# Order of the score products and place of the value products in a four-engine attention loop

## The chip, the cores and the metric

One core of one Trainium2 chip runs the whole program. The metric is device time in microseconds (us), the median of several runs. The engines are TensorE (PE; its weight loads are shown apart as PEld), VectorE (DVE), ScalarE (ACT), GpSimd (POOL) and SyncE (SP). Each works through its own instructions in order and waits for the others on semaphores.

## The reference

Two transformer layers on x of 2 x 1024 x 128, all float32. Layer 0 is attention with 32 query heads of 64 over 16 key and value heads, with ALiBi slopes and a causal mask, then a gated feed-forward. Layer 1 is attention with 16 heads and a causal mask, then a mixture of 8 experts. The change touches the attention loop, which both layers share. Cut to what matters:

```python
q, k, v = split(layernorm(x) @ W_qkv)           # heads of 64
scores = einsum('bhqd,bhkd->bhqk', q, k) / 8 + slope[h] * (k_pos - q_pos)
scores = where(k_pos <= q_pos, scores, -inf)
attn = softmax(scores)
x = x + einsum('bhqk,bhkd->bhqd', attn, v) @ W_out
```

Layer 1 has no slopes and adds a bias after W_out.

## The kernel before, in words

**Units, tiles, steps.** A *unit* is a pair of heads (0 and 1) of one batch entry. Layer 0 has 32 units, layer 1 has 16. A unit has 8 *tiles* t = 0 to 7 of 128 queries. One loop step s works on tile t = s % 8 of unit s // 8, and the causal mask makes tile t need (t + 1) * 128 keys. Tiles 0 to 3 have one chunk of up to 512 keys, tiles 4 to 7 have a second chunk of 128 to 512 keys (`chunks`, L288).

**The stages of a tile.** TensorE makes the scores of both heads (`scores`, L430; L445). q and k are kept as a rounded high part and a low rest, so a score is the sum of three products, qh·kh, qh·kl and ql·kh, which build up in the same place of PSUM. Head 0 uses rows 0 to 63 of TensorE, head 1 rows 64 to 127, so that two products of different heads can run at once. VectorE adds the position bias and takes the row maximum, head 0 and then head 1, in one reduction each (`most`, L575; L585). ScalarE takes the exponential and its row sum (`exp`, L528). VectorE makes the reciprocal (`recip`, L605), GpSimd multiplies by it (L398). Three steps later (LAG = 3) TensorE transposes the result into a ring of three PSUM banks, TP0, TP1 and PJ (`turn`, L449; L461), and ScalarE and VectorE move the two halves of the queries to SBUF, as a_PT (`move`, L537 and L596). TensorE multiplies these with the values into the bank O (`values`, L476).

**Groups.** Four query tiles make one group q for the values. The even, *narrow* group (tiles 0 to 3) has 4 key tiles, the odd, *wide* group (tiles 4 to 7) has 8. Key tiles 0 to 4 of a wide group are 512 columns wide, 5, 6 and 7 are 384, 256 and 128. `values_due` (L291) says at which step which key tiles are multiplied: the narrow group in tiles 7 and 1 of the running unit, the wide group in tiles 3, 4, 5 and 6 of the next unit, two key tiles in each. When a group is done ScalarE copies O to SBUF (L562), and a later step multiplies that with W_out (`out`, L489).

**The order on TensorE** is written out by hand at the end of `tensor`. In each step: the turn of chunk 0 of tile s - 3, the scores of tile s, the turn of chunk 1 of tile s - 3, the output product, the projections of q and k of a coming chunk (L425 to L427), the values. So in tile 5: turn, scores, values; in tile 7: turn, scores, second turn (of tile 4), values.

**Signals around the scores.** Before the first product of a chunk, each head waits until VectorE has read that head's scores of the step before (`maxed`, L443), because both steps use the same PSUM. TensorE's queue is in order, so a wait of head 1 also holds back the products of head 0 behind it. The products are issued by chunk, then by part, then by head: h0, h1, h0, h1, and so on. After the last one the step signals `scored` once (L447), and VectorE waits for it before head 0's reduction (L579).

Of the kernel before, what the change touches and what calls it, by code (L numbers as in the profile page):

```python
# [19 lines left out]
D = 64  # L20
# [39 lines left out]
def wait(eng, sem, value):  # L60

    if isinstance(value, int) and value <= 0:
        return
    eng.wait_ge(sem, value)
# [3 lines left out]
class Norm:  # L68
# [121 lines left out]
    def tensor(self, pe, steps=range(NT // LANES)):  # L190
        nc = self.core.nc
        for g in steps:
            pe.wait_ge(self.xn_ready, g + 1)
            if g >= 2:
                pe.wait_ge(self.rounded if self.exact else self.split, g - 1)
            for n in range(LANES):
                last = nc.tensor.transpose(self.core.TP[g % 2][:, n * P:(n + 1) * P],  # L197
                                           self.xn[:, g * LANES + n, :], self.core.ident[:])
            last.then_inc(self.turned, 1)
# [3 lines left out]
class Attention:  # L203
# [87 lines left out]
    def values_due(self, s):  # L291

        e = s - LAG - 4
        q, part = e // 4, e % 4
        if not 0 <= q < self.n // 4 or (q % 2 == 0 and part % 2):
            return None, ()
        return q, (2 * part, 2 * part + 1) if q % 2 else (part, part + 1)

    def outed(self, s):
        for late in (7, 9):  # L300
# [108 lines left out]
    def tensor(self, pe):  # L409
        nc, core, n = self.core.nc, self.core, self.n  # L410

        def project(u, m):
            p, b, k = u // BATCH, u % BATCH, (u // BATCH) % 2
            part, half = 1 - m % 2, m // 2
            tok = slice(b * SEQ + half * 512, b * SEQ + (half + 1) * 512)
            if m == 0:
                wait(pe, self.w_ready, p + 1)
            if half == 0:
                wait(pe, self.split_lo, self.split_count(u, m) - 2 + 1)
            elif u > 0:  # L420
                wait(pe, self.maxed, 2 * (QT * u - 1) + m % 2 + 1)
            else:
                wait(pe, self.split_lo, self.split_count(u, m) - 2 + 1)
            out = core.S[m % 2][:, 512:1024]
            nc.tensor.matmul(out, self.w_hi[k][:, part, :], self.xh[:, tok], start=True, stop=False)  # L425
            nc.tensor.matmul(out, self.w_lo[k][:, part, :], self.xh[:, tok], start=False, stop=False)
            nc.tensor.matmul(out, self.w_hi[k][:, part, :], self.xl[:, tok], start=False, stop=True)\  # L427
                .then_inc(self.projects, 1)

        def scores(s):  # L430
            u, t = s // QT, s % QT
            if t % 4 == 0:
                wait(pe, self.split_lo, self.split_count(u, 1 if t == 0 else 3) + 1)
            for c in self.chunks(s):
                if t == 4 and c == 1 and u + 1 < self.units:
                    wait(pe, self.split_lo, self.split_count(u + 1, 1) + 1)
                k0, k1 = c * 512, min((c + 1) * 512, (t + 1) * P)
                kh, kl = self.split_of(u, 2 * c)
                qh, ql = (q[:, t % 4 * P:(t % 4 + 1) * P] for q in self.split_of(u, 1 + 2 * (t // 4)))
                for i, (q, k) in enumerate(((qh, kh), (qh, kl), (ql, kh))):  # L440
                    for h in range(2):
                        if i == 0:
                            wait(pe, self.maxed, 2 * (s - 1) + h + 1)  # L443
                        rows = slice(h * D, (h + 1) * D)
                        mm = nc.tensor.matmul(core.S[h][:, k0:k1], q[rows, :], k[rows, 0:k1 - k0],  # L445
                                              start=(i == 0), stop=(i == 2))
            mm.then_inc(self.scored, 1)  # L447

        def turn(e, c):  # L449


            rs = [self.fill["turn", e, c, half] for half in range(2)]
            tiles = range(4 * c, min(4 * c + 4, e % QT + 1))
            for h in range(2):
                wait(pe, self.normed, 2 * e + h + 1)
                for k in tiles:
                    for half in range(2):
                        if h == 0 and k == tiles[0]:
                            self.wait_emptied(pe, rs[half] - 3)
                        rows, col = slice(half * D, (half + 1) * D), (h * len(tiles) + k - tiles[0]) * D  # L460
                        mm = nc.tensor.transpose(self.bank(rs[half])[:, col:col + D],  # L461
                                                 self.prob[h][e % 4][rows, k * P:(k + 1) * P], core.ident[rows, rows])
                        if h == 1 and k == tiles[-1]:
                            mm.then_inc(self.filled, 1)

        def values(q, k):
            u, g = q // 2, q % 2
            p, b = u // BATCH, u % BATCH
            if k == 0:
                for half in range(2):  # L470
                    self.wait_emptied(pe, self.last_turn(4 * q + 3, half))
                wait(pe, self.o_copied, q)
            lo = max(0, k - 4 * g) * P
            for h in range(2):
                j = p if self.nq == 2 else 2 * p + h
                mm = nc.tensor.matmul(core.O[h * D:(h + 1) * D, lo:512], self.V[:, b * QT + k, j * D:(j + 1) * D],  # L476
                                      self.PT[g][:, h, k, lo:512], start=(k == 0), stop=(k == 4 * g + 3))
            if k == 4 * g + 3:
                mm.then_inc(self.valued, 1)

        def out(q):
            p = q // 2 // BATCH
            wait(pe, self.o_copied, q + 1)
            if q % 4 == 0:
                wait(pe, self.w_o_loaded[p % 2], 16 * (p // 2 + 1))
            r = self.fill["out", q]
            self.wait_emptied(pe, r - 3)
            for k in range(4):
                mm = nc.tensor.matmul(self.bank(r)[:, k * C:(k + 1) * C], self.o_sb[q % 2][:, k * P:(k + 1) * P],  # L489
                                      self.w_o[p % 2][:], start=True, stop=True)  # L490
            mm.then_inc(self.filled, 1)

        for m in range(2):
            project(0, m)
        for s in self.steps():
            e = s - LAG
            turns = self.chunks(e)
            if 0 in turns:
                turn(e, 0)
            if s < n:  # L500
                scores(s)
            if 1 in turns:
                turn(e, 1)
            if (q := self.outed(s)) is not None:
                out(q)
            for pj in self.projected(s):
                project(*pj)
            q, tiles = self.values_due(s)
            for k in tiles:
                values(q, k)  # L510
# [55 lines left out]
    def vector(self, dve):  # L566
        nc, core, n = self.core.nc, self.core, self.n
# [7 lines left out]
        def most(s, h):  # L575
            t, p = s % QT, s // (BATCH * QT)
            nk = (t + 1) * P
            if h == 0:
                wait(dve, self.scored, s + 1)  # L579
            if s >= 4:  # L580
                wait(dve, self.filled, self.last_turn(s - 4, 1) + 1)
            if s >= 4:
                wait(dve, self.exped, 2 * (s - 4) + h + 1)
            slope = float(self.slopes[2 * p + h]) if self.alibi else 1.0
            nc.vector.tensor_tensor_reduce(  # L585
                out=self.prob[h][s % 4][:, 0:nk], in0=core.S[h][:, 0:nk], in1=self.rel[:, SEQ - nk:SEQ],
                scale=-slope / 8, scalar=3e38, op0=ALU.add, op1=ALU.min,
                accum_out=self.neg_max[:, h, s % 4:s % 4 + 1]).then_inc(self.maxed, 1)
# [30 lines left out]
        for s in self.steps():  # L619
            for pj in self.projected(s - 1)[:1]:  # L620
                project(*pj)
            if 0 <= s - 2 < n:
                recip(s - 2)
            turns = self.chunks(s - LAG)
            if 0 in turns:
                move(s - LAG, 0)
            if s < n:
                most(s, 0)
                most(s, 1)
            if 1 in turns:  # L630
                move(s - LAG, 1)
            if (q := self.outed(s)) is not None:
                add(q)
            for pj in self.projected(s - 1)[1:]:
                project(*pj)
# [530 lines left out]
```

## Time and profile before

| what | value |
|---|---|
| median of 3 runs | 1588.3 us (1584.54 to 1594.88) |
| the profiled execution, its own time | 1587.68 us |
| its span, first to last instruction | 1585.8 us |
| mean granted TensorE clock | 0.976 |

How to read it: the profile is of one execution. Busy time is the time in which an engine has an instruction running; for TensorE the ends of products are modelled, and the starts are what to go by. A timeline lists instructions in order of their start, and merges neighbours of one kind ("x8"); a float32 product appears as two instructions. In brackets stands the idle time of the engine before an instruction and what ended it.

### The profile page before, as it was taken

To read this page: it belongs to the slowest core of one execution; us is meant where nothing else is said; L and a number is where in the kernel's file an instruction comes from. 1 tells how busy PE (TensorE), PEld (TensorE's weight loads), DVE (VectorE), ACT (ScalarE), POOL (GpSimd) and SP (SyncE) were. 2 spreads that over 40 slices of the span, in tenths; PEclk is the share of its full clock that TensorE was granted. 3 is DMA by queue.
4 is the path that set the end of the run, shared out by engine and by line. 5 is a ranking of instruction groups with operands and counts; after the bars stand their busy time and mean duration, and the time that the engine had idled before them with its cause. 6 is when DMAs were issued, how large, how long until landed. Compare 5 with 4: busy or idle time off the path is not lost. (4 is left out here: it accounts for less than half of the span.)

```text
span 1585.8 us, 39035 instructions
## 1 busy us (share of the span) xinstructions
PE 1456.6 (92%) x14462; PEld 956.5 (60%) x14462; DVE 1136.3 (72%) x3007; ACT 1091.9 (69%) x2610; POOL 617.1 (39%) x868
## 2 busy tenths in 40 slices
PE   5899999999999999999999996877999999999993
PEld 4566666666666666666666664555666666666652
DVE  5677777777777777777777775356777777777763
ACT  4777777777777777777777775246777777777753
POOL 2344444444444444444444432013444444444430
PEclk9999999999999999999999998979999999999995
DMA  1000000000000000000000000000000000000000
GB/s 50 5 2 7 7 2 7 7 1 7 7 2 7 7 7 2 7 7 2 7 7 1 4 2 16 7 17 5 1 7 7 2 6 7 2 7 3 1 2 28
DMA packets 19440, 10.99 MB, mean 7 GB/s; under 512 B 7849, under 2 KB 18994, under 8 KB 19250
## 3 DMA queue, kind: packets, MB, share of 16 engines
q1 hardware_dynamic: 19250, 8.47, 2.0%
q8 instruction: 118, 1.93, 0.5%
q14 instruction: 72, 0.59, 0.1%
HBM read 7.41 MB, written 1.05 MB: 5 GB/s over the span
## 5 line engine op out<-in xcount | busy, mean ns | idle before, releaser
L398 POOL TENSOR_SCALAR a_prob<-a_prob,a_recip 128x128 f32<-128x128 f32 (+7 forms) x768 | 567.5, 752 | 846.9 <-DVE a_recip L605 846.9
L528 ACT ACTIVATE a_prob<-a_prob,a_neg_max 128x128 f32<-128x128 f32 (+7 forms) x768 | 593.3, 773 | 167.0 <-DVE a_neg_max L585 160.9
L585 DVE CUSTOM_DVE_ANT_0 a_prob<-scores,a_rel 128x128 f32<-128x128 f32 (+7 forms) x768 | 550.0, 754 | 139.8 <-PE scores L445 134.1
L476 PE MATMUL O<-a_PT,a_V 128*64 128x512 f32 (+3 forms) x2304 | 433.8, 498 | 0.0
L461 PE MATMUL TP<-ident,a_prob 64*128 64x64 f32 x4616 | 367.6, 231 | 14.1 <-ACT a_PT L537 7.9
L461 PEld LDWEIGHTS TP<-ident,a_prob 64*128 64x128 f32 x4616 | 278.7, 138 | 162.9 <-issue 121.5
L445 PE MATMUL scores<-a_Kh,a_Qh 64*128 64x512 f32 (+3 forms) x1152 | 277.2, 391 | 30.0 <-DVE a_neg_max L585 27.1
L596 DVE COPY a_PT<-TP 128x512 f32<-128x512 f32 (+3 forms) x384 | 211.4, 551 | 61.6 <-PE TP L461 61.6
L537 ACT ACTIVATE a_PT<-TP 128x512 f32<-128x512 f32 (+3 forms) x385 | 188.5, 490 | 96.0 <-PE TP L461 51.8
L461 PE MATMUL PJ<-ident,a_prob 64*128 64x64 f32 x2296 | 237.5, 231 | 8.6 <-ACT a_PT L537 3.9
L476 PEld LDWEIGHTS O<-a_PT,a_V 128*64 128x64 f32 x2304 | 140.2, 136 | 171.4 <-issue 124.5
L445 PE MATMUL scores<-a_Kl,a_Qh 64*128 64x512 f32 (+3 forms) x1152 | 236.4, 349 | 0.0
L461 PEld LDWEIGHTS PJ<-ident,a_prob 64*128 64x128 f32 x2296 | 180.1, 138 | 82.8 <-issue 59.3
L445 PE MATMUL scores<-a_Kh,a_Ql 64*128 64x512 f32 (+3 forms) x1152 | 228.8, 344 | 0.0
L445 PEld LDWEIGHTS scores<-a_Kh,a_Qh 64*128 64x128 f32 x1152 | 139.9, 190 | 61.5 <-DVE a_neg_max L585 44.8
L528 ACT ACTIVATION_READ_ACCUMULATOR a_prob<-a_prob,a_neg_max 128x1 f32 x768 | 147.2, 192 | 0.0
L445 PEld LDWEIGHTS scores<-a_Kh,a_Ql 64*128 64x128 f32 x1152 | 133.4, 185 | 12.1
L445 PEld LDWEIGHTS scores<-a_Kl,a_Qh 64*128 64x128 f32 x1152 | 129.7, 186 | 8.2
L596 DVE COPY a_PT<-PJ 128x384 f32<-128x384 f32 (+2 forms) x192 | 106.0, 552 | 31.2 <-PE PJ L461 31.2
L537 ACT ACTIVATE a_PT<-PJ 128x512 f32<-128x512 f32 (+3 forms) x191 | 93.1, 488 | 46.9 <-PE TP L461 40.4
L572 DVE TENSOR_TENSOR a_Kl<-scores,a_Kh 128x512 fp32r<-128x512 f32 x96 | 66.4, 692 | 66.6 <-ACT a_Kh L519 66.6
L519 ACT ACTIVATE a_Kh<-scores 128x512 fp32r<-128x512 f32 x96 | 57.4, 598 | 58.5 <-PE scores L427 58.4
(137 smaller groups left out, 1376.8 us busy)
## 6 DMA issues: line engine op xcount, KB each, us to landing
x<-L_attn_inputs SPq DMA_DIRECT2D x4, 256.0 KB, 4.3
a_raw<-L_attn_W_qkv SPq DMA_DIRECT2D x16, 64.0 KB, 2.0
a_raw<-L_attn_W_qkv SPq DMA_DIRECT2D x32, 32.0 KB, 1.9
a_w_o<-L_attn_W_out SPq DMA_DIRECT2D x16, 64.0 KB, 1.8
out<-x SPq DMA_DIRECT2D x1, 1024.0 KB, 6.0
a_wv<-L_attn_W_qkv SPq DMA_DIRECT2D x1, 512.0 KB, 6.2
a_wv<-L_attn_Wv SPq DMA_DIRECT2D x1, 512.0 KB, 3.7
a_raw<-L_attn_Wq SPq DMA_DIRECT2D x8, 64.0 KB, 2.2
```

Source lines behind the costliest of these rows:

```text
L398: nc.gpsimd.tensor_scalar(p, p, self.recip[:, h, e % 4:e % 4 + 1], 0.0, ALU.mult, ALU.add)\
L445: mm = nc.tensor.matmul(core.S[h][:, k0:k1], q[rows, :], k[rows, 0:k1 - k0], start=(i == 0), stop=(i == 2))
L461: mm = nc.tensor.transpose(self.bank(rs[half])[:, col:col + D], self.prob[h][e % 4][rows, k * P:(k + 1) * P], core.ident[rows, rows])
L476: mm = nc.tensor.matmul(core.O[h * D:(h + 1) * D, lo:512], self.V[:, b * QT + k, j * D:(j + 1) * D], self.PT[g][:, h, k, lo:512], start=(k ...
L519: nc.scalar.activation(self.split_of(u, m)[0][:], core.S[m % 2][:, 512:1024], ACT.Copy)\
L528: nc.scalar.activation(p[:, 0:nk], p[:, 0:nk], ACT.Exp, bias=self.neg_max[:, h, e % 4:e % 4 + 1], scale=-1.0, accum_out=self.row_sum[:, h, ...
L537: nc.scalar.activation(self.PT[t // 4][:, :, 4 * c:4 * c + nk, q0:q0 + D], self.bank(r)[:, 0:2 * nk * D].rearrange("p (h k q) -> p h k q", ...
L572: nc.vector.tensor_tensor(lo[:], core.S[m % 2][:, 512:1024], hi[:].bitcast(F32), ALU.subtract)\
L585: nc.vector.tensor_tensor_reduce(out=self.prob[h][s % 4][:, 0:nk], in0=core.S[h][:, 0:nk], in1=self.rel[:, SEQ - nk:SEQ], scale=-slope / 8 ...
L596: nc.vector.tensor_copy(self.PT[t // 4][:, :, 4 * c:4 * c + nk, q0:q0 + D], self.bank(r)[:, 0:2 * nk * D].rearrange("p (h k q) -> p h k q" ...
```

## The change

`values_due` gives a wide group's eight key tiles out in another way: tiles 0 and 1 in tile 3 (as before), 2 in tile 4, 3 and 4 in tile 5, and 5, 6 and 7 in tile 6 (before: 2 and 3, 4 and 5, 6 and 7). The narrow group stays.

`scores` first lists a step's products (by chunk, then by part) and then issues them with a `lead`: in tiles 5, 6 and 7 head 1 is three products behind head 0, so that head 0 issues three alone, then three pairs follow, then head 1 issues three alone. In tiles 0 to 4 the lead is 0 and the order is the one of before. Each head signals `scored` after its own last product, two signals a step in place of one, and VectorE waits before each head's reduction for that head's signal. The waits for `maxed` stand before the same products as before.

```diff
@@ values_due
-        return q, (2 * part, 2 * part + 1) if q % 2 else (part, part + 1)
+        return q, (range(0, 2), range(2, 3), range(3, 5), range(5, 8))[part] if q % 2 else (part, part + 1)
@@ scores
+            products = []
             for c in self.chunks(s):
-                if t == 4 and c == 1 and u + 1 < self.units:
-                    wait(pe, self.split_lo, self.split_count(u + 1, 1) + 1)
                 k0, k1 = c * 512, min((c + 1) * 512, (t + 1) * P)
                 kh, kl = self.split_of(u, 2 * c)
                 qh, ql = (q[:, t % 4 * P:(t % 4 + 1) * P] for q in self.split_of(u, 1 + 2 * (t // 4)))
-                for i, (q, k) in enumerate(((qh, kh), (qh, kl), (ql, kh))):
-                    for h in range(2):
-                        if i == 0:
-                            wait(pe, self.maxed, 2 * (s - 1) + h + 1)
-                        rows = slice(h * D, (h + 1) * D)
-                        mm = nc.tensor.matmul(core.S[h][:, k0:k1], q[rows, :], k[rows, 0:k1 - k0],
-                                              start=(i == 0), stop=(i == 2))
-            mm.then_inc(self.scored, 1)
+                products += [(c, i, q, k, k0, k1) for i, (q, k) in enumerate(((qh, kh), (qh, kl), (ql, kh)))]
+            lead = 3 if t >= 5 else 0
+            for j in range(len(products) + lead):
+                for h in range(2):
+                    i = j - lead * h
+                    if not 0 <= i < len(products):
+                        continue
+                    c, part, q, k, k0, k1 = products[i]
+                    if part == 0:
+                        wait(pe, self.maxed, 2 * (s - 1) + h + 1)
+                        if t == 4 and c == 1 and h == 0 and u + 1 < self.units:
+                            wait(pe, self.split_lo, self.split_count(u + 1, 1) + 1)
+                    rows = slice(h * D, (h + 1) * D)
+                    mm = nc.tensor.matmul(core.S[h][:, k0:k1], q[rows, :], k[rows, 0:k1 - k0],
+                                          start=(part == 0), stop=(part == 2))
+                    if i == len(products) - 1:
+                        mm.then_inc(self.scored, 1)
@@ most
-            if h == 0:
-                wait(dve, self.scored, s + 1)
+            wait(dve, self.scored, 2 * s + h + 1)
```

## Rows read from the trace of the kernel before

**Rows 1.** The page's part 1: busy time, share of the span, instructions

```profile
PE 1456.6 (92%) x14462; PEld 956.5 (60%) x14462; DVE 1136.3 (72%) x3007; ACT 1091.9 (69%) x2610; POOL 617.1 (39%) x868
```

**Rows 2.** Windows: bounds, length, then busy time of PE, PEld, DVE, ACT, POOL, granted clock

```profile
500.00:700.00 200.00, 194.04 (x2037) 126.20 (x2037) 152.78 (x406) 147.09 (x350) 88.15 (x128) 1.00 0.02 5
602.22:630.94 28.72, 27.87 (x294) 18.13 (x292) 21.85 (x59) 21.16 (x50) 12.61 (x19) 1.00 0.01 1
```

**Rows 3.** Timeline of PE, tiles 4 to 6: start, length, engine, line, operation

```profile
603.65 1.94 PE L476 MATMUL O<-a_PT,a_V 128*64 128x512 f32 x8
605.52 0.27 PE L461 MATMUL PJ<-ident,a_prob 64*128 64x64 f32 x1
...
605.91 0.48 PE L445 MATMUL scores<-a_Kh,a_Qh 64*128 64x512 f32 x2
...
607.13 1.72 PE L476 MATMUL O<-a_PT,a_V 128*64 128x512 f32 x8
608.79 0.27 PE L461 MATMUL TP<-ident,a_prob 64*128 64x64 f32 x1
...
609.31 0.48 PE L445 MATMUL scores<-a_Kh,a_Qh 64*128 64x512 f32 x2
609.62 0.39 PE L445 MATMUL scores<-a_Kl,a_Qh 64*128 64x512 f32 x2
609.85 0.40 PE L445 MATMUL scores<-a_Kh,a_Ql 64*128 64x512 f32 x2
...
610.71 0.87 PE L476 MATMUL O<-a_PT,a_V 128*64 128x256 f32 x8
611.51 0.71 PE L461 MATMUL TP<-ident,a_prob 64*128 64x64 f32 x16
```

**Rows 4.** Timeline of PE, tile 7, to the next unit's first turn

```profile
612.03 0.48 PE L445 MATMUL scores<-a_Kh,a_Qh 64*128 64x512 f32 x1
612.99 0.50 PE L445 MATMUL scores<-a_Kh,a_Qh 64*128 64x512 f32 x1 [0.48 <-DVE a_neg_max L585]
...
614.26 0.28 PE L461 MATMUL PJ<-ident,a_prob 64*128 64x64 f32 x2
614.48 0.28 PE L461 MATMUL TP<-ident,a_prob 64*128 64x64 f32 x2
614.69 1.72 PE L476 MATMUL O<-a_PT,a_V 128*64 128x512 f32 x8
616.35 0.27 PE L461 MATMUL TP<-ident,a_prob 64*128 64x64 f32 x1
```

**Rows 5.** Timeline of DVE: end of tile 6's head 1, start of tile 7's head 0

```profile
612.85 0.08 DVE L585 DVE_READ_ACCUMULATOR2_ANT a_neg_max<- 128x1 f32 x1
...
614.68 1.23 DVE L585 CUSTOM_DVE_ANT_0 a_prob<-scores,a_rel 128x1024 f32<-128x1024 f32 x1 [1.08 <-PE scores L445]
```

**Rows 6.** Timeline, tile 0: projections on all 128 rows, and a weight load

```profile
619.60 0.40 PE L427 MATMUL scores<-a_xl,a_w_hi 128*128 128x512 f32 x1
619.60 0.19 PEld L425 LDWEIGHTS scores<-a_xh,a_w_hi 128*128 128x128 f32 x1
619.83 0.40 PE L425 MATMUL scores<-a_xh,a_w_hi 128*128 128x512 f32 x1
```

**Rows 7.** Timelines of PE and ACT, tile 1: first turn, ACT's move, second turn

```profile
620.62 0.72 PE L461 MATMUL TP<-ident,a_prob 64*128 64x64 f32 x16
...
621.37 0.60 ACT L537 ACTIVATE a_PT<-TP 128x512 f32<-128x512 f32 x1 [0.74 <-PE TP L461]
...
622.02 0.27 PE L461 MATMUL TP<-ident,a_prob 64*128 64x64 f32 x1 [0.22 <-ACT a_PT L537]
```

**Rows 8.** Timeline of ACT, tile 6: the wide group's O copied

```profile
613.00 0.58 ACT L562 ACTIVATE a_o_sb<-O 128x512 f32<-128x512 f32 x1
```

**Rows 9.** Waits, whole span: who waited for whom, us in total, times, longest

```profile
PEld TP L461 <- ACT a_PT L537: 30.4, 97, 0.8
...
PEld PJ L461 <- ACT a_PT L537: 15.0, 47, 0.8
```

## The prediction

> **What bounds the kernel now.** I read the busy shares first: TensorE is busy 92% of the span, no other engine over 72% [rows 1]. A share is only an average, so next came the windows. Over 200 us in the middle TensorE is busy 194.04 us, and in one unit (from the first transpose of tile 4 to that of the next unit's tile 4) 27.87 of 28.72 us, with a granted clock of 1.00, the 2.4 GHz level [rows 2]. Both attention loops together run 48 such units (32 and 16), so a change of 0.1 us in a unit is worth 4.8 us.
>
> Then the order of TensorE's work in that unit. From the value products of tile 4 at 603.65 to the transposes of tile 7 at 611.51 each group starts where the one before ends, and no row carries an idle time: values 603.65, turn 605.52, scores 605.91, values 607.13, turn 608.79, scores 609.31, values 610.71, turn 611.51 [rows 3]. VectorE and ScalarE are the ones that wait there. So in tiles 4 to 6 TensorE sets the pace, and whatever is added to it there is added to the unit. The one large hole is in tile 7: head 0's first product starts at 612.03, the next one only at 612.99, behind head 1's maximum of tile 6 [rows 4], which VectorE writes by 612.93 (612.85 + 0.08) [rows 5].
>
> **What a slot costs.** Two heads' products use the two halves of TensorE's rows and run side by side: at tile 6 a pair of 512 columns starts 0.23 us after the pair before (609.62 to 609.85), and the first pair behind the transposes takes 0.31 (609.31 to 609.62) [rows 3]. A single product of 512 columns takes as long as a pair: in tile 7 head 1 is one slot behind, its last product starts with the PJ transposes at 614.26 (those use head 0's half), and the transposes that need its half begin at 614.48, 0.22 later [rows 4]. The projections, one product at a time on all rows, also stand 0.23 apart (619.60 to 619.83) [rows 6]. So a slot with one head in it saves nothing.
>
> **The lead of three, tiles 5 to 7.** Before, the six products of each head fill six slots. After, there are nine: three with head 0 alone, three with both (head 0's second chunk beside head 1's first, which is 512 wide and sets the slot), three with head 1 alone. In each of the three tiles that adds three slots of 512 columns, 3 x 0.23 = 0.69 us; the narrower second chunk costs what it did.
> - Tile 5: scores 607.13 - 605.91 = 1.22 before, 1.91 after.
> - Tile 6: 610.71 - 609.31 = 1.40 before, 2.09 after [rows 3].
> - Tile 7: before, from 612.03 to the transposes on head 1's half at 614.48, 2.45 us, of which 0.31 + 5 x 0.23 = 1.46 is work and 0.99 the wait (with the one-slot skew that it causes) [rows 4]. After, 1.46 + 0.69 = 2.15 if the wait goes.
>
> **The moved value products.** Tiles 4, 5 and 6 give 1.87, 1.66 and 0.80 us to them now [rows 3]. A tile of 512 columns is half of 1.87, 0.93; the one of 384 then 1.66 - 0.93 = 0.73; those of 256 and 128 together 0.80. After: 0.93 (one tile) in 4, 1.87 (two of 512) in 5, 0.73 + 0.80 = 1.53 in 6. The sum stays 4.33; the move costs nothing by itself. It gives VectorE time: tiles 5 and 6 start earlier against what follows.
>
> **Does the wait of tile 7 go?** I carry the unit forward from 603.65. Tile 5's transposes start at 604.58, scores 604.97 to 606.88, values to 608.75; tile 6's transposes (0.52) to 609.27, scores to 611.36, values to 612.89; tile 7's transposes to 613.41, 1.38 later than 612.03. Tile 6's scores start as before (609.27 against 609.31), and head 0's last product starts 0.31 + 4 x 0.23 = 1.23 later, close to when the last pair starts now, so both maxima come within 0.1 us of 612.93, say 613.0. Head 1's first product in tile 7 comes three slots in, at 613.41 + 0.77 = 614.18. It has over 1 us to spare; the wait goes, and would be gone with no lead at all. So tile 7 takes 2.15 in place of 2.45, and at the narrow group's values TensorE is 1.38 - 0.30 = 1.08 us behind the old unit: 3 x 0.69 - 0.99 = 1.08.
>
> **Is it given back later?** VectorE starts head 0's reduction of tile 7 0.4 us behind that head's last product (614.64), near 615.07 against 614.68 [rows 5], and with two of 1.23 us is done near 617.5. The scores of the next tile 0, which wait for it, now begin at 616.35 + 1.08 + 0.52 = 617.95 (616.35 is the turn's start in [rows 4]). No wait, but nothing won: in tiles 0 to 2 the second turn waits until ScalarE has emptied the bank that the first turn filled. In tile 1 ScalarE stands idle 0.74 us for that fill, starts at 621.37, 0.75 after the turn's first transpose at 620.62, and lets TensorE on at 622.02, 1.40 after it [rows 7]. That distance runs from TensorE's own turn, so a later TensorE moves it along whole. ScalarE's copy of O in tile 6 (at 613.00 now, [rows 8]) must wait for the wide group's last product, near 613.1; it comes 0.1 us later at most, and the bank that its successor empties is wanted past 615.5.
>
> **Costed at nothing.** The second signal of a step: the transposes behind the last product of tile 7, which signals, start beside it with no gap [rows 4]. The extra wait of VectorE before head 1's reduction: up to tile 4 head 1's last product starts beside head 0's, so it finds its signal there; in tiles 5 to 7 that signal comes some 0.7 us after head 0's, inside head 0's reduction (1.23 us in tile 7, [rows 5]). Nothing is queued behind it that TensorE lacks. No trace row shows the wait; between 0 and one 0.08 us read of the accumulator [rows 5] a step, I take 0, as VectorE has 1.08 us idle before that reduction. No DMA and no other queue is touched.
>
> **The sum.** 46 units pay 1.08 us; the first unit of each loop has no wide group beside it and more room on TensorE, so I count those two half: 47 x 1.08 = 51 us. The profiled execution took 1587.7 us, 0.6 under the median of the runs, so the time is 1638 us, 3.2% slower.
>
> The unshown price is a lone product behind another on the same half. From below it is 0.22 [rows 4], from above the 0.31 of a first product [rows 3]. I take 0.23, the spacing of [rows 6], where the next weights load beside a product on the same rows (0.19 us, started with it at 619.60). At 0.31 the nine added slots cost 0.72 more a unit, 34 us: 1672. From below, half of the bank waits of [rows 9] might shrink all the same, (30.4 + 15.0) / 2 = 23 us: 1615.
>
> **Rivals.**
> - The bank waits vanish whole, because VectorE and ScalarE now run ahead of TensorE: 51 - 45 = +6 us [rows 9], 1593 us. For it: there are three a unit and the other engines do gain room. Against it: ScalarE already idles before those fills [rows 7].
> - Faster: TensorE is not the bound in tiles 5 and 6 and the added slots fall into idle time, while the wait in tile 7 goes: 47 x 0.99 = 47 us won, 1541 us. It decides from 0.69 us of idle time of TensorE in each of these tiles; [rows 3] show none.
> - The lead does not free tile 7: were head 1's maximum of tile 6 later than 614.18, only the cost would stay, 47 x 2.07 = 97 us, 1685 us. My working leaves it a margin of over 1 us.
> - Weight loads come bare between lone products. Five products a tile stand behind another on their own half with the other half empty; 15 x 0.19 us [rows 6] x 47 = 134 us more, 1772 us. Against it: in [rows 6] the loads lie beside products on the same rows at a spacing of 0.23. The Trainium skill, page "TensorE: Matmul & The Clock Gate", section "Part 3: Packing small matmuls — row/col tiling", says that a weight load overlaps running products only where the row group differs, which would give this result. The projections' rows speak against it here.
>
> **How the numbers follow.** Forecast 0.80, with its own range of 1615 to 1672; bank waits gone 0.06; faster 0.05; wait kept 0.06; bare loads 0.03. The range that should hold 8 in 10 is the forecast's. A difference under 1% is about what a measurement of this kernel cannot tell from none. Slower by over 1%: 0.80 + 0.06 + 0.03 = 0.89; within 1%: 0.06; faster: 0.05.
>
> **What would show it.** Right: the unit grows from 28.72 to about 29.8 us; in tiles 5 and 6 scores take 1.91 and 2.09 us; in tile 7 products follow each other without the hole at its start; head 0's reduction starts before head 1's products end; the 1.40 us of tile 1 stay. Wrong: a spacing of lone products over 0.3 or under 0.2 us; idle time of TensorE in tiles 5 to 7; a wait for head 1's maximum that is still there; a unit below 28.7.

## The result and the profile after

The changed kernel takes 1569.9 us (1569.67 to 1570.67 in 4 runs), the kernel before 1586.4. The ratio is 0.9889 with a 95% interval of 0.9866 to 0.9913: 1.1% faster, where 3.2% slower was forecast. The profiled span went from 1585.8 to 1568.0 us.

Two lines of the changed kernel's page: the busy times, which answer to [rows 1], and the group of each head's first score products (busy time, mean ns, idle time ahead of it). Before, that group had 277.2 us busy and 30.0 us idle, 27.1 of them for VectorE's maxima.

```profile
PE 1457.2 (93%) x14462; PEld 982.6 (63%) x14462; DVE 1145.4 (73%) x3007; ACT 1089.5 (69%) x2610; POOL 613.6 (39%) x868
...
L452 PE MATMUL scores<-a_Kh,a_Qh 64*128 64x512 f32 (+3 forms) x1152 | 287.2, 393 | 3.9 <-DVE a_Ql L580 2.8
```

TensorE's instructions and busy time are as before; what went is the idle time ahead of those products. The windows, which answer to [rows 2], the second from tile 4's first transpose to the next unit's:

```profile
500.00:700.00 200.00, 196.17 (x2053) 131.54 (x2051) 155.06 (x407) 148.46 (x354) 88.86 (x129) 1.00 0.02 5
597.06:625.45 28.39, 27.84 (x295) 18.68 (x294) 22.05 (x59) 21.11 (x50) 12.58 (x19) 1.00 0.00 1
```

A steady unit is 28.39 us long, 0.33 less than 28.72; 46 of them make 15 us. The first unit of each loop, which has no wide group beside it, fell from 27.96 to 26.68 and from 27.99 to 26.71 us, 2.6 us for both. Together that is about the 17.8 us of the span.

Where in the unit? The timeline of TensorE, tiles 4 to 7 of the changed kernel (answers to [rows 3] and [rows 4]):

```profile
598.50 1.08 PE L484 MATMUL O<-a_PT,a_V 128*64 128x512 f32 x4
599.51 0.27 PE L469 MATMUL PJ<-ident,a_prob 64*128 64x64 f32 x1
...
599.90 0.47 PE L452 MATMUL scores<-a_Kh,a_Qh 64*128 64x512 f32 x1
600.21 0.39 PE L452 MATMUL scores<-a_Kl,a_Qh 64*128 64x512 f32 x1
600.23 0.50 PE L452 MATMUL scores<-a_Kh,a_Qh 64*128 64x512 f32 x1
600.44 0.39 PE L452 MATMUL scores<-a_Kh,a_Ql 64*128 64x512 f32 x1
600.57 0.39 PE L452 MATMUL scores<-a_Kl,a_Qh 64*128 64x512 f32 x1
600.68 0.27 PE L452 MATMUL scores<-a_Kh,a_Qh 64*128 64x256 f32 x1
...
601.46 1.94 PE L484 MATMUL O<-a_PT,a_V 128*64 128x512 f32 x8
603.33 0.27 PE L469 MATMUL TP<-ident,a_prob 64*128 64x64 f32 x1
...
603.85 0.53 PE L452 MATMUL scores<-a_Kh,a_Qh 64*128 64x512 f32 x2
604.17 0.51 PE L452 MATMUL scores<-a_Kl,a_Qh 64*128 64x512 f32 x2
...
605.37 1.52 PE L484 MATMUL O<-a_PT,a_V 128*64 128x384 f32 x12
606.81 0.71 PE L469 MATMUL TP<-ident,a_prob 64*128 64x64 f32 x16
607.33 0.69 PE L452 MATMUL scores<-a_Kh,a_Qh 64*128 64x512 f32 x2
...
609.22 1.73 PE L484 MATMUL O<-a_PT,a_V 128*64 128x512 f32 x8
```

The rows to look at are those of tile 5. A score product is one row each here, and a row with x2 holds two of them. By program order head 0 issues four products and then head 1 its first. Head 0's fourth is the narrow one of its second chunk, 64x256, and it starts at 600.68. Head 1's first is the second 64x512 product of Kh and Qh, and it starts at 600.23, ahead of head 0's third (600.44) and fourth. **It overtook them.** In tile 6 the first products of both heads are one merged row (x2, 0.53 long), then the second ones: the heads still run as pairs, though the program issues them three apart. So at a lead of three the lone slots of the prediction do not exist.

| TensorE, us | before | forecast | after |
|---|---|---|---|
| tile 4 values | 1.87 | 0.93 | 1.01 |
| tile 5 scores | 1.22 | 1.91 | 1.56 |
| tile 5 values | 1.66 | 1.87 | 1.87 |
| tile 6 scores | 1.40 | 2.09 | 1.52 |
| tile 6 values | 0.80 | 1.53 | 1.44 |
| tile 7, scores to values | 2.66 | 2.36 | 1.89 |

Each number is a difference of starts in the rows above (601.46 - 599.90 = 1.56). Together with the turns, tile 4's values to tile 7's values took 11.04 us before, were forecast at 12.12 and take 10.72.

VectorE's timeline (answers to [rows 5]; end of head 1's reduction of tile 4, that of tile 6, start of head 0's of tile 7):

```profile
600.09 0.08 DVE L592 DVE_READ_ACCUMULATOR2_ANT a_neg_max<- 128x1 f32 x1
...
607.38 0.08 DVE L592 DVE_READ_ACCUMULATOR2_ANT a_neg_max<- 128x1 f32 x1
...
609.00 1.23 DVE L592 CUSTOM_DVE_ANT_0 a_prob<-scores,a_rel 128x1024 f32<-128x1024 f32 x1 [0.72 <-PE scores L452]
```

Head 1's maximum of tile 4 is there at 600.17, and head 1's first product of tile 5 starts 0.06 us later: the move of the value products, which brought tile 5 forward, put a new wait of 0.33 us there. In tile 7 the maximum comes at 607.46, 0.13 us after head 0's first product, where it came 0.90 us after it before.

### The profile page after: what moved, and what is told of

The parts are those of the page before. It is cut to its first block and busy times, and to the rows that moved or that the text cites. A ratio compares the mean times of both kernels' runs of the same rounds, so it can differ in the third digit from the quotient of the medians.

```text
span 1568.0 us, 39035 instructions
## 1 busy us (share of the span) xinstructions
PE 1457.2 (93%) x14462; PEld 982.6 (63%) x14462; DVE 1145.4 (73%) x3007; ACT 1089.5 (69%) x2610; POOL 613.6 (39%) x868
## 5 line engine op out<-in xcount | busy, mean ns | idle before, releaser
L452 PE MATMUL scores<-a_Kh,a_Qh 64*128 64x512 f32 (+3 forms) x1152 | 287.2, 393 | 3.9 <-DVE a_Ql L580 2.8
L452 PE MATMUL scores<-a_Kl,a_Qh 64*128 64x512 f32 (+3 forms) x1152 | 257.3, 345 | 0.0
L452 PE MATMUL scores<-a_Kh,a_Ql 64*128 64x512 f32 (+3 forms) x1152 | 252.4, 344 | 0.0
L452 PEld LDWEIGHTS scores<-a_Kh,a_Qh 64*128 64x128 f32 x1152 | 157.3, 189 | 16.0 <-DVE a_Ql L580 4.0
L452 PEld LDWEIGHTS scores<-a_Kh,a_Ql 64*128 64x128 f32 x1152 | 160.0, 185 | 10.5
L452 PEld LDWEIGHTS scores<-a_Kl,a_Qh 64*128 64x128 f32 x1152 | 160.3, 186 | 5.1
```

## Experiments

The first four were meant to tell apart the parts of the change and two readings of the queue. All expectations call strict program order *theory O*. *Theory H* let each half of TensorE's rows work off its own products without limit; it became *theory W*, with a limit, after the first four runs.

**The value products alone**, and then **the lead alone** with its signals:

```diff
 # on the kernel before
-        return q, (2 * part, 2 * part + 1) if q % 2 else (part, part + 1)
+        return q, (range(0, 2), range(2, 3), range(3, 5), range(5, 8))[part] if q % 2 else (part, part + 1)
```

```diff
 # on the changed kernel
-        return q, (range(0, 2), range(2, 3), range(3, 5), range(5, 8))[part] if q % 2 else (part, part + 1)
+        return q, (2 * part, 2 * part + 1) if q % 2 else (part, part + 1)
```

> Only the new places of the wide group's value products; order of the score products and the one signal as before. Theory H (TensorE's two row halves each work off their own products: a product starts when it has been issued and its own half is free, so head 1's products overtake head 0's waiting ones): the lead gives little by itself, head 1's first product in tiles 5 and 7 starts at the same time as in the changed kernel, since VectorE's maximum of the tile before releases it; 1568 to 1580 us, unit 28.4 to 28.6 us. Theory O (products start strictly in program order, as the prediction had it): the move alone takes the 0.99 us wait of tile 7 and adds about 0.3 us in tile 5, 1555 to 1570 us, and the lead would then be a cost of 2 us a unit on top, which the changed kernel does not show. Theory L (the lead is what won, by head 0's early signal): 1583 to 1595 us.

> Only the lead of three with a signal for each head; the value products as before. Theory H: in tiles 5 and 6 head 1 starts within 0.1 us of head 0; in tile 7 head 1 still starts at VectorE's maximum and ends TensorE's scores when it did before, so little is won: 1578 to 1592 us. Theory O: 1638 to 1655 us (0.69 us more in each of tiles 5 and 6). Theory L: 1565 to 1575 us.

Values alone: 1575.8 us, ratio 0.9933 (0.9920 to 0.9946), a steady unit of 28.44 us. Lead alone: 1593.9 us, ratio 1.0044 (1.0032 to 1.0057), 28.83 us. So the move of the value products makes 0.28 of the 0.33 us of a steady unit, and the lead without it costs 0.11. The lead alone is 2 us over what H allowed for it: it has a small price of its own. The timeline of TensorE with the values alone, tile 5:

```profile
628.24 0.83 PE L445 MATMUL scores<-a_Kh,a_Qh 64*128 64x512 f32 x2
628.58 0.72 PE L445 MATMUL scores<-a_Kl,a_Qh 64*128 64x512 f32 x2
...
629.81 1.94 PE L476 MATMUL O<-a_PT,a_V 128*64 128x512 f32 x8
```

Scores take 629.81 - 628.24 = 1.57 us, as with the lead (1.56): head 1's maximum sets the end in both. On top of the move the lead wins 0.05 us in a steady unit, 2 us in all, and some more in the first units of the loops. There it works without the move too. The first loop's first unit with the values alone, then with the lead alone:

```profile
57.17:85.13 27.96, 24.99 (x261) 17.04 (x262) 21.98 (x62) 21.14 (x51) 12.16 (x17) 1.00 0.00 1
```

```profile
57.09:83.78 26.69, 25.48 (x261) 18.02 (x262) 22.27 (x62) 21.39 (x52) 12.25 (x17) 1.00 0.01 1
```

That is 1.3 us, as much as the changed kernel won there, in a unit in which TensorE has more idle time (24.99 of 27.96 us busy). The second loop's first unit took 29.71 us with the values alone, at a granted clock of 0.93, and cannot be compared with 26.71 at 1.00.

**The order alone.** To have the queue without the waits, TensorE waits for both maxima ahead of a tile's first product. The control keeps the pairs; one kernel issues head 0's six products and then head 1's six, another head 1 three behind head 0.

```diff
 # on the kernel before, in scores; the control has no "if t >= 5"
+            wait(pe, self.maxed, 2 * (s - 1) + 2)
+            order = [(i, h) for i in range(len(products)) for h in range(2)]
+            if t >= 5:
+                order.sort(key=lambda ih: ih[1])                             # six
+                order.sort(key=lambda ih: (ih[0] + 3 * ih[1], ih[1]))        # three
 ...
```

> The control: the kernel before, but TensorE waits for both heads' maxima ahead of a tile's first product; products in pairs as before. Both theories: the wait of tile 7 stays and the one-slot skew goes, 1583 to 1598 us.

> The kernel before, but TensorE waits for both heads' maxima ahead of a tile's first product, and in tiles 5 to 7 issues all six products of head 0 and then all six of head 1; one signal, value products as before. To be held against the control with the same waits and pairs. Theory H: within 0.2 us a unit of the control (10 us), head 1's first product starting within 0.1 us of head 0's. Theory O: twelve lone slots where there were six pairs, 1.06 + 1.23 + 1.41 = 3.7 us more a unit, 170 us over the control.

> The control with both waits ahead of the products, and head 1's products issued three behind head 0's in tiles 5 to 7; nothing else. This is the step of the prediction alone, with no wait in it. Theory O (strictly in order): three lone slots more in each tile, 2.07 us a unit, some 97 us over the control's 1595 us: 1690 us. Theory W (a product can start ahead of up to three issued products that still wait for the other half): head 1 starts 0.03 to 0.12 us behind head 0, 0.1 to 0.4 us a unit over the control: 1597 to 1615 us.

Control: 1595.4 us (1.0057; 1.0044 to 1.0070), unit 28.70. Six: 1688.1 us (1.0624; 1.0603 to 1.0645), unit 30.43, 93 us over the control. Both theories missed: H allowed 10 us, O asked for 170. The 1.73 us of 46 steady units make 80 of the 93; the two first units, at a lower granted clock (last section), make 11. The timeline of TensorE with six, tile 6:

```profile
680.85 0.47 PE L449 MATMUL scores<-a_Kh,a_Qh 64*128 64x512 f32 x1
681.16 0.39 PE L449 MATMUL scores<-a_Kl,a_Qh 64*128 64x512 f32 x1
681.39 0.39 PE L449 MATMUL scores<-a_Kh,a_Ql 64*128 64x512 f32 x1
681.40 0.56 PE L449 MATMUL scores<-a_Kh,a_Qh 64*128 64x512 f32 x2
```

Head 1's first product, the seventh in order, starts at 681.40, right when head 0's third starts (681.39). Three of head 0, the fourth to sixth, are then still ahead of it in the queue. So a product here overtakes up to three that wait, not any number. A lead of three is just inside that reach: at its start head 0's first runs and three wait. Tile 6 of the control, and then of the kernel with three:

```profile
639.67 0.48 PE L447 MATMUL scores<-a_Kh,a_Qh 64*128 64x512 f32 x2
639.99 0.39 PE L447 MATMUL scores<-a_Kl,a_Qh 64*128 64x512 f32 x2
...
641.07 0.87 PE L478 MATMUL O<-a_PT,a_V 128*64 128x256 f32 x8
```

```profile
649.82 0.53 PE L449 MATMUL scores<-a_Kh,a_Qh 64*128 64x512 f32 x2
650.14 0.50 PE L449 MATMUL scores<-a_Kl,a_Qh 64*128 64x512 f32 x2
...
651.32 0.87 PE L480 MATMUL O<-a_PT,a_V 128*64 128x256 f32 x8
```

Scores take 1.50 us with three (651.32 - 649.82) and 1.40 in the control, not 2.09. Over the unit it is 29.03 against 28.70, 0.33 us for three tiles, where the prediction had 2.07. The total is 1612.8 us (1.0148; 1.0124 to 1.0172), 17 over the control (14 by the two ratios, as the two ran at different times), in the range of W. This is the prediction's step by itself, and it is refuted.

**More lead** on the changed kernel:

```diff
-            lead = 3 if t >= 5 else 0
+            lead = 6 if t >= 5 else 0
 ...
+            lead = 4 if t >= 5 else 0
 ...
+            lead = 1 if t >= 5 else 0
```

> The changed kernel with a lead of six in place of three in tiles 5 to 7, so that head 0's six products are issued before head 1's first. Theory W: head 1's first product starts when head 0's third has started, 0.5 to 0.6 us in, where the changed kernel had 0.33, 0.03 and 0.19; some 0.8 to 1.1 us a unit, 1605 to 1625 us. A queue for each half without a limit: 1568 to 1575 us. Strictly in order: 1.06 + 1.23 + 1.41 us lone slots more than pairs a unit, far over 1640 us.

> The changed kernel with a lead of four in place of three in tiles 5 to 7. Theory W (a product overtakes at most three issued ones that wait for the other half): head 1's first product starts with head 0's second, 0.31 us in: nothing in tile 5 (its maximum comes at 0.33 us anyway), 0.2 to 0.3 us in tile 6, 0.1 in tile 7, 0.3 to 0.4 us a unit, 1583 to 1592 us. If the reach were longer than four: 1568 to 1573 us. If shorter than three, the step from a lead of three to four would be 0.23 us in each of the three tiles, 0.7 us a unit: 1600 us.

> The changed kernel with a lead of one in place of three in tiles 5 to 7. Theory W: head 0's second product is issued ahead of head 1's wait and is not held up in tile 7 (wait 0.19 us, the first product lasts 0.31), nor much in tile 5 (0.33), and head 1 lags less where there is no wait (0.117 us in tile 6 at a lead of three): 0 to 0.2 us a unit under the changed kernel, 1560 to 1571 us. If it is the depth of three that wins: near the value products moved alone, 1574 to 1577 us.

Six: 1624.6 us (1.0222; 1.0196 to 1.0247), unit 29.45. Four: 1587.1 us (1.0000; 0.9988 to 1.0011), unit 28.74, so one product more gives the whole gain back. One: 1570.6 us (0.9891; 0.9874 to 0.9908), unit 28.40, the same as three. All three lie in the ranges of W, six and one close to the upper end. The timeline with four, tile 6:

```profile
637.16 0.47 PE L452 MATMUL scores<-a_Kh,a_Qh 64*128 64x512 f32 x1
637.48 0.39 PE L452 MATMUL scores<-a_Kl,a_Qh 64*128 64x512 f32 x1
637.48 0.50 PE L452 MATMUL scores<-a_Kh,a_Qh 64*128 64x512 f32 x1
...
638.89 1.52 PE L484 MATMUL O<-a_PT,a_V 128*64 128x384 f32 x12
```

Head 1 starts with head 0's second product, 0.32 us in; at a lead of three it was inside one merged row with the first. Scores take 1.73 us against 1.52.

**The signals alone** on the kernel before (lead 0, a signal for each head):

```diff
 # on the changed kernel
-        return q, (range(0, 2), range(2, 3), range(3, 5), range(5, 8))[part] if q % 2 else (part, part + 1)
+        return q, (2 * part, 2 * part + 1) if q % 2 else (part, part + 1)
 ...
-            lead = 3 if t >= 5 else 0
+            lead = 0
```

> The kernel before with a signal and a VectorE wait for each head; order of the products and places of the value products as before. Both theories: head 1's last product starts beside head 0's or a slot behind (tile 7), so head 0's reduction of tile 7 can start 0.2 us earlier and nothing else moves: 1580 to 1588 us.

1586.2 us, ratio 0.9988 (0.9971 to 1.0006): nothing that can be measured.

**Half tiles.** The change leaves waits of 0.33 us in tile 5 and 0.19 in tile 7. Dealing the wide group out in halves of 256 columns gives VectorE time ahead of both:

```diff
 # on the changed kernel; values(q, k, c0, c1) multiplies columns c0 to c1 (its own lines and its callers left out)
+        wide = (((0, 0, 512), (1, 0, 256)), ((1, 256, 512), (2, 0, 512)), ((3, 0, 512), (4, 0, 256)),
+                ((4, 256, 512), (5, 0, 512), (6, 0, 512), (7, 0, 512)))
+        return q, wide[part] if q % 2 else ((part, 0, 512), (part + 1, 0, 512))
 ...
-            lead = 3 if t >= 5 else 0
+            lead = 0          # second kernel
+            lead = 1 if t >= 5 else 0          # third kernel
```

> The changed kernel with the wide group's value products dealt out in half tiles of 256 columns: key tiles 0 and half of 1 in tile 3, the rest of 1 and 2 in tile 4, 3 and half of 4 in tile 5, the rest of 4 with 5, 6 and 7 in tile 6. By theory W what is left to win are the waits for head 1's maximum, 0.3 us in tile 5 and 0.2 us in tile 7; VectorE gets 0.45 us more ahead of tile 5 and of tile 7. 0.2 to 0.45 us a unit: 1548 to 1562 us.

> The half tiles with no lead at all, a signal for each head. With the half tiles no wait for head 1's maximum is left in tiles 5 to 7, and a lead of three only costs its lag, 0.12 + 0.11 + 0.10 us a unit. Theory W: 0.2 to 0.35 us a unit under the half tiles with the lead: 1538 to 1547 us in steady units, 2.5 us back in the first unit of each loop. If the lead itself is worth something without a wait: 1555 us or over.

> The half tiles with a lead of one in tiles 5 to 7. Theory W: the lag of a lead of one lies between those of none and of three; it keeps what the lead gives in the first units: 1538 to 1552 us.

With the lead of three: 1555.1 us (0.9789; 0.9764 to 0.9813), unit 28.08. With no lead: 1545.6 us (0.9744; 0.9728 to 0.9761), unit 27.82. With one: 1547.2 us (0.9746; 0.9731 to 0.9761), unit 27.80. The timeline of TensorE with no lead, scores and values of tiles 5, 6 and 7:

```profile
615.91 0.48 PE L454 MATMUL scores<-a_Kh,a_Qh 64*128 64x512 f32 x2
...
617.13 1.51 PE L486 MATMUL O<-a_PT,a_V 128*64 128x512 f32 x8
...
619.09 0.53 PE L454 MATMUL scores<-a_Kh,a_Qh 64*128 64x512 f32 x2
...
620.53 1.95 PE L486 MATMUL O<-a_PT,a_V 128*64 128x256 f32 x16
...
622.93 0.48 PE L454 MATMUL scores<-a_Kh,a_Qh 64*128 64x512 f32 x2
...
624.62 1.73 PE L486 MATMUL O<-a_PT,a_V 128*64 128x512 f32 x8
```

Scores take 1.22, 1.44 and 1.69 us (tile 7 with its second turn): the waits are all but gone, and so is the lag of the lead. All three versions beat both kernels. Where hardly a wait is left, a lead brings nothing: none and one are alike, and three costs 0.26 us a unit.

## Why the prediction was wrong, point by point

- **What bounds the kernel**: right. TensorE was the bound in tiles 4 to 6, and the hole in tile 7 was what could be won. The half tiles with no lead, whose arithmetic is the same and whose waits are shorter, won 2.6% over the kernel before.
- **What a slot costs**: right as a price, 0.23 us for a lone product (681.16 to 681.39 with six, before head 1 joins). It was put on slots that do not exist at a lead of three.
- **"In each of the three tiles that adds three slots of 512 columns"**: this step failed. It took the order of issue for the order of execution. Measured: 0.33 us a unit for all three tiles with no wait in play (three against the control), in place of 2.07. What the order of issue does set is whom a wait holds back: behind head 1's wait stood head 0's second product in the kernel before, and nothing of head 0's first chunk in the changed one. That TensorE's queue is in order, as the part on signals ahead of the prediction has it, holds for these waits, but not for the starts of products on different halves.
- **The evidence was in [rows 4]**, and I read over it. Turns issue PJ, TP, PJ, TP (the two halves of the queries for head 0, then for head 1; PJ sits on head 0's rows, TP on head 1's). In tile 7 the trace has both PJ transposes at 614.26 in one merged row and then both TP at 614.48: head 1's PJ transpose had overtaken head 0's TP, which waited for head 1's last product. I used these very rows for the price of a lone slot.
- The Trainium skill, page "TensorE: Matmul & The Clock Gate", section "Part 3: Packing small matmuls — row/col tiling", says that products stay in program order in start and end. That is what I had reckoned with without naming it. The trace does not agree: in tile 5 after, 600.23 stands ahead of 600.44, and [rows 4] have the two PJ ahead of the first TP. The measurement decides.
- **The moved value products**: their sum and sizes were right (1.01, 1.87, 1.44 against 0.93, 1.87, 1.53), and that they take away tile 7's wait, mostly. Missed: tile 5, which they bring forward by 0.86 us, now waits 0.33 us for head 1. In the forecast the lone slots hid that. The move, costed at nothing, is what won: 0.28 of the 0.33 us of a steady unit.
- **Given back later**: the distance of tile 1 was right. The timeline of the changed kernel in tile 1, which answers to [rows 7], and the bank waits, which answer to [rows 9]:

```profile
615.12 0.71 PE L469 MATMUL TP<-ident,a_prob 64*128 64x64 f32 x16
...
616.52 0.27 PE L469 MATMUL TP<-ident,a_prob 64*128 64x64 f32 x1 [0.22 <-ACT a_PT L545]
```

```profile
PEld TP L469 <- ACT a_PT L545: 36.2, 97, 0.8
...
PEld PJ L469 <- ACT a_PT L545: 17.7, 47, 0.8
```

  The distance is 1.40 us as before, and the bank waits grew from 45.4 to 53.9 us. This kernel alone does not test the claim, as its TensorE came earlier and not 1.08 us later. The one with a lead of six does: its unit is 0.73 us longer than before and 1.06 longer than the changed kernel's, the distance in tile 1 stays 1.40 us, and the bank waits are 54.5 us (36.5 + 18.0). So the rival in which they vanish was wrong.
- **Costed at nothing**: right for the signals (0.9988).
- **The rivals**: "faster" was the sign that came, not its mechanism: it asked for idle time of TensorE in tiles 5 and 6, and there was none; no such time was needed. Bare weight loads did not show: products of one half stand 0.23 us apart (600.21 to 600.44). Nor did the kept wait: head 1's first product in tile 7 still comes 0.19 us after head 0's, but TensorE no longer stands idle for it.

Not settled: why head 1, issued three behind, ends 0.10 to 0.12 us after head 0 where neither waits (scores of 1.50 against 1.40 us in tile 6 of three and control). With a lead of one there is no such lag in tile 6: the scores take 1.40 us. But tile 7 is then 0.10 us longer than with three (2.00 against 1.90 from first score to values, medians of the units), so the unit comes out the same.

## What to carry to other kernels

Where two halves of TensorE work on different products, the order in the program says which waits hold back what, not which products run together; within a reach of a few products (three here) the two halves still run side by side. So first give the late operand time: here the place of the value products won most, and with the half tiles no lead was needed. Where a wait is left, put the product that waits a place or more behind, but no more than the reach: one did as much as three, and four gave the gain back. Before pricing an order by the program, look in the trace for two neighbours that stand there the other way round.

## What the runs showed of the hardware that was not expected

In this loop a product on one half of the rows started ahead of up to three issued products of the other half: at a lead of 3 head 1 starts beside head 0's first product, at 4 beside its second (0.32 us in), at 6 beside its third (0.55 us in, 681.40 - 680.85). What sets the limit is not shown.

With both waits ahead of each tile the first unit ran partly at the lower clock. The windows of 50 to 80 us, kernel before and control:

```profile
50.00:80.00 30.00, 25.82 (x267) 17.95 (x266) 22.75 (x69) 23.06 (x60) 12.56 (x18) 1.00 0.01 1
```

```profile
50.00:80.00 30.00, 23.53 (x232) 17.04 (x230) 20.88 (x62) 21.38 (x55) 11.71 (x16) 0.89 0.00 1
```

TensorE was busy 23.53 us there against 25.82, and the granted clock was 0.89, a mix of the levels of 2.4 and 1.2 GHz, against 1.00. The control's steady unit is as short as before (28.70 against 28.72), so its 0.6% lies outside the steady units. The first units make 5.5 us of it: 30.56 and 30.91 us, both at a granted clock of 0.89, against 27.96 and 27.99 at 1.00. With three they take 33.76 and 31.30 us (0.75 and 0.89), with six 36.86 and 35.71 (0.72 and 0.80).
